# Score products on row halves, second-attention scores made query by key, and masked scores written with the factor -1/16 under a minimum

### What does this kernel compute?

```python
# first attention: 8 query heads in 4 groups, head size 64, window of 256 over a block cache
scores = einsum('bghtd,bgsd->bghts', qg, k_all) * 256.0 ** (-0.5)
scores = where(allowed, scores, -inf)
p = softmax(scores, axis=-1)
o = einsum('bghts,bgsd->bghtd', p, v_all)        # then @ Wo.T
# second attention: 16 heads of size 32, causal over the 64 tokens of a sequence
q, k, v = x @ Wq.T + bq, x @ Wk.T + bk, x @ Wv.T + bv
scores = where(causal, einsum('bhqd,bhkd->bhqk', q, k) / sqrt(32), -inf)
attn = einsum('bhqk,bhkd->bhqd', softmax(scores, axis=-1), v)
x = x + attn @ Wo.T + bo
```

### What does the change do?

The score products of a pair of groups are issued together, each on the 64 rows that are its own, into two of four banks (0, 1, 6, 7); the queries are loaded without the zero halves. Masked probabilities have eight buffers, of four before. The last tile of the weighted values is taken over all 128 rows. The four first scores of the next turn come as two pairs, both ahead of the second expert product. In the second attention queries and keys change places: the block layout (`ka_blk`) holds the keys, the product gives query by key, and the copies and the sixteen transposes after it are gone; the new values are projected per sequence in two column halves, and the weighted values are 32 products of 64 output rows. The division of the outputs is one instruction for each pair, of four. The masked scores of the first attention are written times -1/16 with a minimum as the accumulated value, which is the exponential's bias directly; its factor is -1, and the separate multiplication of the maximum is gone. The weights of the second attention are laid out on the host to suit. `query_columns` is renamed `key_columns` and takes `w_a_k`, and the zeroing of the queries' block is dropped.

```diff
-                    for g2 in range(2):
-                        rows = slice(64 * g2, 64 * g2 + 64)
-                        sp.dma_start(q_blk[rows, j, :, :, g2, :].rearrange("p b g n -> p (b g) n"), source[rows]).then_inc(q_loaded[j], 16)
+                    sp.dma_start(q_blk[:, j].rearrange("p b n -> p (b n)"),
+                                 q_turned[bass.ds(i * PT + j, 1)].rearrange("a p n -> p (a n)")).then_inc(q_loaded[j], 16)
...
+        SCORE_BANKS = (0, 1, 6, 7)
...
-                pe.wait_ge(q_loaded[j], i * 32 + 32)
-                pe.wait_ge(keys_cop.sem, keys_cop.at(i, 3 * (j + 1)))
-                pe.wait_ge(masked.sem, masked.at(i, s + 1 - 2))
-                pe.matmul(bank[s % 2][:, 0:SPAN], q_blk[:, j, b, g // 2, g % 2, :],
-                          k_t[:, j, g // 2, b * SPAN:(b + 1) * SPAN], start=True, stop=True).then_inc(scored.sem, 1)
+                pe.wait_ge(q_loaded[j], i * 16 + 16)
+                pe.wait_ge(keys_cop.sem, keys_cop.at(i, 3 * (j + 1) if s < 2 else 3 * PT))
+                pe.wait_ge(masked.sem, masked.at(i, s + 2 - 4))
+                for g2 in range(2):
+                    rows = slice(64 * g2, 64 * g2 + 64)
+                    pe.matmul(bank[SCORE_BANKS[g + g2]][:, 0:SPAN], q_blk[rows, j, 2 * b + g // 2, :],
+                              k_t[rows, j, g // 2, b * SPAN:(b + 1) * SPAN], start=True, stop=True).then_inc(scored.sem, 1)
 
...
                 for c in range(3):
-                    mm = pe.transpose(bank[2 + s % 2][:, c * P:(c + 1) * P], pc[:, s % 4, c * P:(c + 1) * P], ident)
+                    mm = pe.transpose(bank[2 + s % 2][:, c * P:(c + 1) * P], pc[:, s % 8, c * P:(c + 1) * P], ident)
                 mm.then_inc(p_tr.sem, 1)
...
-                    r = slice(T * b, T * b + T) if tile == 4 else slice(0, P)
                     for g2 in range(2):
                         g = 2 * (m % 2) + g2
-                        mm = pe.matmul(bank[4 + m % 2][64 * g2:64 * g2 + 64, 0:P], kv[r, j, tile, CG * CHD + g * CHD:CG * CHD + (g + 1) * CHD],
-                                       pc_t[r, (2 * m + g2) % 4, c * P:(c + 1) * P], start=(tile in (0, 2)), stop=(tile == 4))
+                        mm = pe.matmul(bank[4 + m % 2][64 * g2:64 * g2 + 64, 0:P], kv[:, j, tile, CG * CHD + g * CHD:CG * CHD + (g + 1) * CHD],
+                                       pc_t[:, (2 * m + g2) % 4, c * P:(c + 1) * P], start=(tile in (0, 2)), stop=(tile == 4))
                 mm.then_inc(pv_done.sem, 1)
 
             def attend(i):
 
...
-                query_columns(i, 1, (0, 1, 2, 3))
-                columns_of(i, w_a_k, o_t, 4, ka_done)
+                key_columns(i, 1, (0, 1, 2, 3))
+                columns_of(i, w_a_q, o_t, 4, qa_done)
                 pe.wait_ge(masked.sem, masked.at(i, STEPS))
                 pe.wait_ge(p_cop.sem, p_cop.at(i, STEPS))
+                pe.wait_ge(ka_act.sem, ka_act.at(i, 1))
                 pe.wait_ge(qa_act.sem, qa_act.at(i, 1))
-                pe.wait_ge(qa_dve.sem, qa_dve.at(i, 1))
-                pe.wait_ge(ka_act.sem, ka_act.at(i, 1))
 
                 for half in range(2):
                     if half == 1:
                         pe.wait_ge(ka_dve.sem, ka_dve.at(i, 1))
+                        pe.wait_ge(qa_dve.sem, qa_dve.at(i, 1))
                     for j in range(PT):
                         for k in (2 * half, 2 * half + 1):
                             for b in range(2):
                                 n = 2 * j + b
-                                mm = pe.matmul(bank[2 + 2 * j + half][64 * b:64 * b + 64, k % 2 * 256:k % 2 * 256 + 256],
-                                               ka_t[:, k, n * T:(n + 1) * T], qa_blk[:, k, n].rearrange("p h t -> p (h t)"), start=True, stop=True)
-                        mm.then_inc(st_done.sem, 1)
-                for j in range(PT):
-
-                    pe.wait_ge(st_act.sem, st_act.at(i, j + 1))
-                    pe.wait_ge(st_dve.sem, st_dve.at(i, j + 1))
+                                mm = pe.matmul(bank[(2, 0)[j] + half][64 * b:64 * b + 64, k % 2 * 256:k % 2 * 256 + 256],
+                                               qa_t[:, k, n * T:(n + 1) * T], ka_blk[:, k, n].rearrange("p h t -> p (h t)"), start=True, stop=True)
+                        mm.then_inc(sa_done.sem, 1)
+
+                for j in range(PT):
+                    for b in range(2):
+                        n = 2 * j + b
+                        for k in range(KD):
+                            for r in range(2):
+                                mm = pe.matmul(bank[6 + j][64 * r:64 * r + 64, 256 * b:256 * b + 256], o_t[:, k, n * T:(n + 1) * T],
+                                               w_a_v[:, k, 256 * r:256 * r + 256], start=(k == 0), stop=(k == KD - 1))
+                    mm.then_inc(va_done.sem, 1)
+                for j in range(PT):
+                    pe.wait_ge(sa_exp.sem, sa_exp.at(i, j + 1))
+                    pe.wait_ge(qa_dve.sem, qa_dve.at(i, 1))
                     for h in range(HP):
-                        mm = pe.transpose(bank[(6, 0)[j] + h // 4][:, (h % 4) * P:(h % 4 + 1) * P],
-                                          st[:, j, h // 4, (h % 4) * P:(h % 4 + 1) * P], ident)
-                    mm.then_inc(sa_done.sem, 1)
-                for j in range(PT):
-                    for k in range(KD):
-                        mm = pe.matmul(bank[2 + j][:], o_t[:, k, j * P:(j + 1) * P], w_a_v[:, k, :], start=(k == 0), stop=(k == KD - 1))
-                    mm.then_inc(va_done.sem, 1)
-                for j in range(PT):
-                    pe.wait_ge(sa_exp.sem, sa_exp.at(i, j + 1))
-                    if j == 1:
-                        pe.wait_ge(sa_mask.sem, sa_mask.at(i, 4))
-                    for h in range(HP):
-                        mm = pe.transpose(bank[(4, 0)[j] + h // 4][:, (h % 4) * P:(h % 4 + 1) * P], pa[:, j, h], ident)
+                        mm = pe.transpose(bank[(4, 2)[j] + h // 4][:, (h % 4) * P:(h % 4 + 1) * P], pa[:, j, h], ident)
                     mm.then_inc(pa_tr.sem, 1)
                 for j in range(PT):
                     pe.wait_ge(pa_act.sem, pa_act.at(i, j + 1))
                     pe.wait_ge(pa_dve.sem, pa_dve.at(i, j + 1))
                     pe.wait_ge(va_cop.sem, va_cop.at(i, 2))
-                    pe.wait_ge(sa_mask.sem, sa_mask.at(i, 2))
                     for h in range(HP):
-                        mm = pe.matmul(bank[(6, 2)[j] + h // 4][:, (h % 4) * P:(h % 4 + 1) * P], pa_t[:, j, h, :],
-                                       va[:, j, :, h * T:(h + 1) * T], start=True, stop=True)
+                        for b in range(2):
+                            mm = pe.matmul(bank[(6, 2)[j]][64 * b:64 * b + 64, h * T:(h + 1) * T], pa_t[:, j, h, b * T:(b + 1) * T],
+                                           va[:, j, b, h * T:(h + 1) * T], start=True, stop=True)
                     mm.then_inc(pva.sem, 1)
...
                     mm.then_inc(x_tr.sem, 1)
-                    if more:
-                        scores(i + 1, j)
+                if more:
+                    scores(i + 1, 0)
...
                             mm = pe.matmul(bank[4 + j][64 * b:64 * b + 64, :], x_t[:, j, k, b * T:(b + 1) * T],
                                            w_exp[:, 2 * j + b, k, :], start=(k == 0), stop=(k == KD - 1))
                     mm.then_inc(c_done.sem, 1)
-                if more:
-                    scores(i + 1, 3)
...
 
             def exp_scores(i, s):
                 b = s // 4 % 2
-                act.wait_ge(negated.sem, negated.at(i, s + 1))
+                act.wait_ge(masked.sem, masked.at(i, s + 1))
                 act.wait_ge(recd.sem, recd.at(i, s + 1 - 4))
-                cols = pc[:, s % 4, b * T:b * T + SPAN]
-                nc.scalar.activation(cols, cols, ACT.Exp, bias=neg_c[:, s % 4:s % 4 + 1], scale=1.0 / 16.0,
+                cols = pc[:, s % 8, b * T:b * T + SPAN]
+                nc.scalar.activation(cols, cols, ACT.Exp, bias=neg_c[:, s % 4:s % 4 + 1], scale=-1.0,
                                      accum_out=sum_c[:, s % 4:s % 4 + 1]).then_inc(exped.sem, 1)
...
-                ins.then_inc(ka_act.sem, 1)
-                for j in range(PT):
-                    act.wait_ge(st_done.sem, st_done.at(i, j + 1))
-                    nc.scalar.copy(st[:, j, 0], bank[2 + 2 * j][:]).then_inc(st_act.sem, 1)
                 for j in range(PT):
                     act.wait_ge(sa_sub.sem, sa_sub.at(i, j + 1))
                     nc.scalar.activation(pa[:, j], pa[:, j], ACT.Exp).then_inc(sa_exp.sem, 1)
                 for j in range(PT):
...
-                    for c in range(2):
-                        ins = nc.scalar.copy(oa_t[:, j, 2 * c:2 * c + 2].rearrange("p h (b t) -> p b h t", b=2),
-                                             bank[4 + j][:, 2 * c * P:2 * (c + 1) * P].rearrange("p (b h t) -> p b h t", b=2, h=2))
-                    ins.then_inc(oa_cop.sem, 1)
```

(89 more changed lines are left out.)

66 lines of the change are left out of this document (23 added, 43 removed).

### Where does the old version spend its time?

How to read it: one execution, slowest core, us unless ns; L and a number is a source line. 1 busy time by engine, 2 the same in 40 slices (tenths; PEclk the granted TensorE clock), 3 DMA queues, 4 the chain that set the end, 5 groups by cost and what they waited for, 6 DMA issues and landing times.

```text
span 1069.0 us, 16913 instructions
## 1 busy us (share of the span) xinstructions
PE 984.1 (92%) x4986; PEld 611.4 (57%) x4986; DVE 611.5 (57%) x1548; ACT 374.7 (35%) x1264; POOL 332.9 (31%) x342
## 2 busy tenths in 40 slices
PE   7689799899999999999999999999999499899996
PEld 3334344476476476476476586575575244656872
DVE  6698871257556646636636736745745375623960
ACT  2343341362452453442452543533432101732100
POOL 6300035047256255255255355363202200000000
PEclk9899899999999999999899999999899699999999
DMA  6544247131380370460650560650741644104420
GB/s 188 166 167 161 102 155 248 38 82 39 111 250 12 143 212 19 171 192 10 216 146 12 201 167 5 228 144 1 256 158 40 220 152 149 40 1 158 158 79 20
DMA packets 54901, 134.00 MB, mean 125 GB/s; under 512 B 16268, under 2 KB 24556, under 8 KB 47459
## 3 DMA queue, kind: packets, MB, share of 16 engines
q1 hardware_dynamic: 37248, 97.62, 26.9%
q0 software_dynamic: 12576, 23.64, 8.1%
q10 hardware_dynamic: 5042, 12.33, 3.6%
HBM read 128.75 MB, written 21.55 MB: 141 GB/s over the span
## 4 chain that ended last, share of the span: by engine, by line
PE 75%; DVE 8%; issue 4%; ACT 3%; POOL 1%; DMA 1%; DVEq 0%; ACTq 0%; POOLq 0%
PE bank L641 7%; PE bank L661 6%; PE bank L786 5%; PE bank L763 5%; PE bank L855 5%; PE bank L920 5%; PE bank L687 5%; PE bank L696 5%; PE bank L731 5%; PE bank L648 4%; PE bank L599 4%; PE bank L565 4%; PE bank L906 3%; PE bank L942 3%; PE bank L718 2%
## 5 line engine op out<-in xcount | busy, mean ns | idle before, releaser
L565 PE MATMUL bank<-arena 128*128 128x512 f32 x256 | 120.3, 625 | 28.3 <-DVE arena L1265 20.6
L565 PEld LDWEIGHTS bank<-arena 128*128 128x128 f32 x256 | 50.1, 201 | 88.9 <-issue 88.4
L641 PE MATMUL bank<-arena 128*128 128x320 f32 x256 | 99.5, 472 | 0.7 <-DVE arena L1349 0.7
L1043 ACT ACTIVATE arena<-arena 128x320 f32<-128x320 f32 x128 | 72.2, 564 | 76.5 <-DVE arena L1353 72.9
L1574 POOL DMA_INDIRECT arena<-kv_new,arena x80 | 79.8, 998 | 32.6 <-issue 23.2
L1349 DVE CUSTOM_DVE_ANT_0 arena<-bank,arena 128x320 f32<-128x320 f32 x128 | 62.8, 491 | 37.8 <-PE bank L641 20.0
L648 PE MATMUL bank<-arena 128*128 128x128 f32 x384 | 67.0, 285 | 15.0 <-DVE arena L1361 10.8
L1374 DVE TENSOR_SCALAR arena<-bank,arena 32x256 f32<-32x256 f32 x64 | 30.9, 482 | 78.8 <-PE bank L687 78.0
L1574 POOL DMA_INDIRECT arena<-in_cache,arena x64 | 65.9, 1030 | 31.2 <-issue 17.6
L648 PEld LDWEIGHTS bank<-arena 128*128 128x128 f32 x384 | 48.6, 145 | 47.2 <-issue 18.9
L1641 POOL TENSOR_TENSOR arena<-arena 128x512 f32<-128x512 f32 x16 | 24.8, 1551 | 156.9 <-DVE arena L1427 156.9
(11 more groups left out here) (194 smaller groups left out, 1818.9 us busy)
## 6 DMA issues: line engine op xcount, KB each, us to landing
arena<-in_w_exp SPq DMA_DIRECT2D x32, 1024.0 KB, 8.6
xh_rows<-arena SPq DMA_DIRECT2D x16, 512.0 KB, 2.7
arena<-in_f_qkv SPq DMA_DIRECT2D x8, 1024.0 KB, 4.8
arena<-in_w_main ACTq DMA_DIRECT2D x10, 512.0 KB
arena<-in_x_t ACTq DMA_DIRECT2D x16, 256.0 KB, 2.6
kv_new<-arena SPq DMA_DIRECT2D x16, 256.0 KB, 2.2
q_turned<-arena SPq DMA_DIRECT2D x16, 256.0 KB, 2.3
arena<-q_turned SPq DMA_DIRECT2D x32, 128.0 KB, 7.8
```

Source lines behind the costliest of these rows:

```text
L565: mm = pe.matmul(bank[2 * u + part][:], x_in[:, u, k, :], w_qkv[:, k, 512 * part:512 * part + 512], start=(k == 0), stop=(k == KD - 1))
L641: pe.matmul(bank[s % 2][:, 0:SPAN], q_blk[:, j, b, g // 2, g % 2, :], k_t[:, j, g // 2, b * SPAN:(b + 1) * SPAN], start=True, stop=True).t ...
L1043: nc.scalar.activation(cols, cols, ACT.Exp, bias=neg_c[:, s % 4:s % 4 + 1], scale=1.0 / 16.0, accum_out=sum_c[:, s % 4:s % 4 + 1]).then_in ...
```

### How fast was the old version?

| what | value |
|---|---|
| median of three runs | 1068.14 us (1068.01 to 1072.11) |
| the profiled execution's own time | 1070.83 us |
| its span in the profile | 1069.0 us |
| mean granted TensorE clock | 0.974 of full speed |
| TensorE busy | 984.1 us (92%), 4986 instructions |
| VectorE busy | 611.5 us (57%), 1548 instructions |
| ScalarE busy | 374.7 us (35%), 1264 instructions |
| GpSimd busy | 332.9 us (31%), 342 instructions |
| share of the chain that ended last | PE 75%, DVE 8%, issue 4%, ACT 3% |
| VectorE, L1353, factor -1/16 on the maximum, 128x1, x128 | mean 154 ns |
| VectorE, L1358, reciprocal of the sums, 128x1, x128 | mean 155 ns |
| VectorE, L1349, read of the accumulator, 128x1, x128 | mean 82 ns |
| ScalarE, L1043, exponential, 128x320, x128 | mean 564 ns |
| ScalarE, L1049, copy of turned probabilities, 128x384, x128 | mean 480 ns |

### What was expected?

TensorE was taken to bound the loop, with VectorE next to pace the first attention. Terms 2.0 + 0.6 + 0.2 + 1.9 - 1.1 - 0.3 = 3.3 us a turn, 27 over eight, gave about 1041; forecast 1040 us, range 1021 to 1055.

### Did it help?

The edit saved 2.8% of the run time.

| | before | changed |
|---|---|---|
| median, us | 1068.98 (1068.01 to 1072.11, 4 runs) | 1039.87 (1038.39 to 1041.03, 4 runs) |
| ratio to before | | 0.9722, 95% interval 0.9696 to 0.9748 |
| span of the profiled execution, us | 1069.0 | 1039.2 |
| mean granted TensorE clock | 0.974 | 0.965 |

The changed kernel is 29.1 us faster. The page of the changed kernel: busy time and its share of the span by engine, then the chain that ended last.

The account below looks back on a forecast made before the run.

Parts of the forecast that it names:

- 2.8 us from the first attention and its scores: Savings per turn: 2.0 us in the first attention's steps and end, 0.6 in scores between expert products, 0.2 at turn start.
- 0.5 us from the second: Second attention, per turn: 1.9 us saved by dropped transposes, less 1.1 for weighted values and 0.3 for the new-value projection.
- Its own sum: All terms per turn, 2.0 + 0.6 + 0.2 + 1.9 - 1.1 - 0.3 = 3.3 us; stated as 27 us over eight.
- Sixteen transposes less, 1.9 us a turn: Second attention: scoring with queries as the held operand drops sixteen transposes, 1.94 us a turn on the chain.
- Weighted values in 64-wide pieces, 1.1 us lost: Second attention: 32 products of 64 columns replace 16 of 128, about 5.1 us where 3.8 are spent, 1.1 lost a turn.
- New values projected in halves, 0.3 us lost: Second attention: projecting the new values in column halves costs 0.3 us more a turn.
- The score pair overlaps on row halves, at 0.6 us: First attention: two score products on separate row halves overlap and cost about 0.6 us, against 1.27 us before.
- the way to slower that was named: Row halves fail to overlap; half/full switches stall TensorE some 0.3 us, 16 times a turn; 1082 us; slower chance 0.03.
- VectorE sets the pace of the first attention at 2.6 us for two steps: First attention: TensorE needs about 2.2 us per two steps, VectorE 2.39 plus gaps of some 0.2, so about 2.6.
- ScalarE, named as the other that might hold the pace: First attention: ScalarE's 2 x (564 + 480) ns plus half a microsecond per two steps may also hold 2.6 us.
- Shorter wait at a turn's start, 0.2 us: Start of each turn: a shorter wait saves 0.2 us a turn.
- Scores between the expert products, 0.6 us saved: Expert stretch: the four scores placed between the expert products save another 0.6 us a turn.

### Why was the prediction right in its time, and where its steps were wrong?

The forecast was 1040 us (1021 to 1055), faster with a chance of 0.93; the median came out at 1039.87 us of 1068.98. The main cause of the 29 us is the second attention: with that part changed alone the kernel took 1048.13 us of 1069.67, 21.5 us less, and a turn went from 77.6 to 74.7 us, as its sixteen transposes are gone and its small products are cheap. With both parts it is 8 us more. The two traces show 3.3 us of that ahead of the first turn's key columns (the products that start the second attention), 2.7 of them in that turn's own first attention, and 2.7 us between there and the last turn's key columns, where the kernel with the second attention alone had one fall of the clock that cost 3.1 us. So over these turns the new first attention gains nothing: its start now falls to the low clock in six turns, which takes back what its products save. The first attention changed alone was not run. The forecast met the time by luck: its misses cancelled. For a usual turn it had 2.8 us from the first attention and its scores, where 0.8 were measured, and 0.5 us from the second, where 2.8 were. (Its own sum, 3.3 us in eight turns, is 26.4 us, which gives 1042 us and not the 1041 or 1040 that it states.)

- **Sixteen transposes less, 1.9 us a turn: right.** From the key columns to the transposes of the probabilities a turn takes 25.69 us, of 27.68. A limit that the forecast did not name is now close behind: the chain of waits goes through GpSimd, whose gathers for the next turn stand ahead of its subtraction, and where one gather came 1.75 us late, in turn six, the stretch took 27.05 us.
- **Weighted values in 64-wide pieces, 1.1 us lost: wrong in its sign.** They take 17.8 / 8 = 2.2 us a turn on TensorE, of 30.6 / 8 = 3.8 us, and the stretch is 0.8 us shorter. The price was taken from the first attention's value products, which hold 64 columns but move 128 (0.07 us a record); the new ones move 64 as well and cost 0.03 us a record. The stretch gains only half of that, since VectorE's sum (1.23 us), reciprocal and division now end it, and TensorE waits 1.13 us for them.
- **New values projected in halves, 0.3 us lost: nothing.** 56.6 us in all, of 56.4.
- **The score pair overlaps on row halves, at 0.6 us: right in kind, mis-sized.** The pair takes 0.74 us, where two products took 1.27 us: 0.54 us behind transposes and 0.73 us right behind the value products. So behind the value products a pair costs what one product did, and no stall of 0.3 us at each switch, the way to slower that was named, is seen. (That way comes by its own terms to 4.8 + 1.1 + 0.3 - 1.9 = 4.3 us a turn, some 1100 us and not 1082.) The value products themselves, whose last tile now goes over all 128 rows, take 0.88 us of 0.95, which the forecast left out; with the first attention put back they took 0.95 us again. The Trainium skill ("TensorEngine Tiling (Array Packing)", Key Properties) says that a change of tiling mode drains TensorE; the 0.73 us of one full product right behind products on column halves, against 0.54 us behind full ones, agrees with it, though no run here separates that cost.
- **VectorE sets the pace of the first attention at 2.6 us for two steps: this step failed.** It adds up busy times and takes their largest. Two steps take 2.74 us, 0.15 us less than before where 0.3 was forecast, and VectorE stands idle 56.7 us ahead of its masks, nearly all of it for scores. ScalarE, named as the other that might hold the pace, is idle 67.0 us ahead of its exponentials, nearly all of it for those masks. With the negation, 154 ns of VectorE in each step, put back, two steps still took 2.74 us. What sets the pace is a round trip in TensorE's order: turn of probabilities 0.49, ScalarE's copy 0.49 and 0.12 until it is seen, value products 0.88, scores 0.74. A score product had covered that copy. With each score pair issued between the two turns of probabilities, where it covers the copy, the kernel was slower still (1045.92 us), since VectorE's division then waits behind the mask of later scores.
- **Shorter wait at a turn's start, 0.2 us: right for the negation, but the clock was missed.** With the negation put back a turn at full clock took 22.15 us from the experts' end to the key columns, and without it, with extra transposes, 21.88: 0.3 us. But TensorE idles 1.69 and 1.01 us just ahead of the first value products, where one score product used to stand between, and the granted clock is 0.50 for the 3 us that follow, in six turns. With extra transposes in that wait the clock stayed at 1.00 and the kernel took 1029.86 us, 10 us less. So from the experts' end to the key columns the change is worth 23.05 - 21.9 = 1.15 us a turn at full clock, where 2.2 were forecast, and a lapse costs 1.4 to 2.0 us in each of six turns, more than that. The kernel before had two lapses of 3.1 us of its own in its trace, and only for that is the net over the turns still a gain. The waits alone don't settle it either: in the seventh turn change, with waits of 1.61 and 1.08 us, the clock stayed up. The Trainium skill ("TensorE: Matmul & The Clock Gate", "HAM oscillation — how this bites in real kernels") describes groups of products that each start at half rate behind a wait, there for a DMA; the trace agrees with the half rate (0.50) and the repetition (six turns).
- **Scores between the expert products, 0.6 us saved: none.** The stretch is 10.04 us before and 10.05 after, and 8.64 and 8.63 us in the last turn, which makes no scores: three products cost 1.40 us there and two pairs 1.42. The fourth product of the kernel before (0.64 us) stood behind the experts, where TensorE goes on to wait for VectorE (1.30 us) and ScalarE (0.60 us), so taking it forward saves nothing. The pairs cost 0.74 us and not 0.6, and the score product that stood between the two groups of transposes covered VectorE's residual addition of 0.70 us; without it TensorE waits some 0.4 us for that addition.

Per turn and over the seven turn changes, the forecast was 3.3 us and 3.4 were measured: 0.8 and not 2.2 from the first attention, 0.0 and not 0.6 from the experts, 2.0 of 1.9 from the transposes, a gain of 0.8 and not a loss of 1.1 from the values, 0.1 from the output, less 0.3 for turn six, where GpSimd's late gather held up the second attention. That was not the clock: with the extra transposes it stayed at 1.00 there, and the stretch to the transposes still took 27.06 us. Of the 2.1 us ahead of the first turn's key columns, that turn's own first attention gives 2.8 (24.39 us from its first score, of 27.15), and the setup ahead of it takes 0.7 us longer; it ended between 202.8 and 204.2 us in the kernels run, and why stays open.

### What carries over to other kernels?

Where several engines pass tiles round a loop, the largest sum of busy times is only a lower bound of its pace: walk the chain from one engine to the next in program order, and look at what each removed instruction was covering, and at which engine the chain goes to next, as here to GpSimd's gathers. Before a product is taken out of a place where TensorE waits, see what the clock does behind that wait; work that nobody needs can be cheaper than none. When small products are priced by others, match both widths, the one held and the one moved.

### What did the runs show of the hardware?

- Float32 products whose held and moved operands are both 64 wide, in pairs on the two column halves, cost 0.03 us a record (64 records in 2.1 us), with 128 moved 0.07 us (12 in 0.88), and 128 held and 128 moved 0.12 us (32 in 3.8).
- Two float32 products of 320 columns on the two row halves took 0.74 us together, one on all rows 0.54 us or, right behind the value products of the first attention, 0.73 us.
- Two waits of TensorE of 1.69 and 1.01 us, with 0.5 us of work between, were followed by 3 us at a granted clock of 0.50 in six of seven turn changes (in the seventh, with 1.61 and 1.08 us, they were not); 22 transposes of about 0.12 us in the same place kept it at 1.00, and made the kernel 10 us faster.
- VectorE's fused mask and accumulated minimum with a factor of -1/16 took 490 ns for 128x320, as the one with a maximum and the factor 1 did (491 ns).
